# Linear attention and a mixture of experts in one kernel: states in column tiles, a third x buffer, later small loads, new lists

**Profile.** The page is one execution under the profiler, slowest core; times in us unless marked ns, Lnnn a source line. Parts: engine busy times, 40 slices in busy tenths (PEclk is TensorE's granted clock), DMA queues, the critical chain, the costliest instruction groups (busy, mean ns, idle before and its releaser), DMA issues.

```text
span 1030.2 us, 22106 instructions
## 1 busy us (share of the span) xinstructions
PE 1007.4 (98%) x8437; PEld 859.6 (83%) x8437; DVE 838.3 (81%) x1776; ACT 422.3 (41%) x750; POOL 537.6 (52%) x440
## 2 busy tenths in 40 slices
PE   6889999999999999999999999999999999999997
PEld 5768888888888888888888888888888888888886
DVE  4888888888978889898788978889888888977554
ACT  5754343434434344343434434344343434422222
POOL 5864545556354463545556345463545556343643
PEclk9999999999999999999999999999999999999999
DMA  5011425345252543425345253444424345231321
GB/s 204 3 47 57 104 63 137 66 117 110 62 144 60 137 83 105 109 58 139 67 114 111 59 142 70 135 83 104 107 64 136 66 121 114 59 107 58 102 82 42
DMA packets 235160, 96.48 MB, mean 94 GB/s; under 512 B 161712, under 2 KB 217520, under 8 KB 235056
## 3 DMA queue, kind: packets, MB, share of 16 engines
q1 hardware_dynamic: 235056, 95.07, 36.1%
HBM read 66.60 MB, written 28.44 MB: 92 GB/s over the span
## 4 chain that ended last, share of the span: by engine, by line
PE 90%; DVE 3%; ACT 2%; DMA 2%; issue 1%; POOL 1%; SPq 0%; DVEq 0%; ACTq 0%; POOLq 0%
PE bank L997 55%; PE y_bank L997 19%; PE bank L1106 6%; PE bank L1122 5%; PE bank L1093 2%; PE bank L1136 2%; PE bank L1148 1%; DMA cw_all<-in_w_qkvo 1%; DMA x_dram<-blocks 0%; DMA cw_all<-cw_dram 0%; DMA expo<-x_dram 0%; ACT wg_hi L580 0%; DVE et L965 0%; DVE x_mid L990 0%; ACT expo L641 0%
## 5 line engine op out<-in xcount | busy, mean ns | idle before, releaser
L997 PE MATMUL bank<-xt_hi,wg_hi 128*128 128x512 f32 x576 | 237.4, 412 | 3.0 <-DVE et L965 2.3
L746 POOL TENSOR_TENSOR h_lo<-et,h_hi 128x512 fp32r<-128x512 f32 x142 | 180.9, 1290 | 96.6 <-ACT h_hi L696 96.4
L997 PE MATMUL bank<-xt_lo,wg_hi 128*128 128x512 f32 x576 | 228.5, 397 | 0.0
L997 PE MATMUL bank<-xt_hi,wg_lo 128*128 128x512 f32 x576 | 228.5, 397 | 0.0
L743 POOL TENSOR_TENSOR et<-et,cw_all 128x512 f32<-128x512 f32 x124 | 163.5, 1339 | 115.1 <-DVE et L971 97.6
L871 DVE TENSOR_TENSOR scores<-bank,cst 128x512 f32<-128x512 f32 x240 | 152.6, 681 | 41.4 <-PE bank L1106 34.1
L997 PE MATMUL y_bank<-wd_hi,h_hi 128*128 128x256 f32 x576 | 165.0, 286 | 0.3 <-POOL h_lo L746 0.3
L997 PE MATMUL y_bank<-wd_hi,h_lo 128*128 128x256 f32 x576 | 161.5, 280 | 0.0
L997 PE MATMUL y_bank<-wd_lo,h_hi 128*128 128x256 f32 x576 | 161.4, 280 | 0.0
L997 PEld LDWEIGHTS bank<-xt_hi,wg_hi 128*128 128x128 f32 x576 | 108.6, 189 | 40.5 <-issue 16.8
L965 DVE SCALAR_TENSOR_TENSOR et<-et,bank 128x512 f32<-128x512 f32 x144 | 95.9, 677 | 48.7 <-ACT et L687 48.6
(11 more groups left out here) (131 smaller groups left out, 1830.5 us busy)
## 6 DMA issues: line engine op xcount, KB each, us to landing
cw_all<-cw_dram SPq DMA_DIRECT2D x124, 256.0 KB, 3.9
x_dram<-blocks SPq DMA_DIRECT2D x112, 128.0 KB, 3.3
out_y<-x_mid SPq DMA_DIRECT2D x32, 256.0 KB, 4.6
x_in<-in_x SPq DMA_DIRECT2D x15, 512.0 KB, 4.8
num_t<-x_dram SPq DMA_DIRECT2D x15, 512.0 KB, 4.1
expo<-x_dram SPq DMA_DIRECT2D x13, 512.0 KB, 4.0
...
```

The lines of the kernel that those rows point to most:

```text
L746: nc.gpsimd.tensor_tensor(h_lo[:, i % HR, :], et[:, i % ET, :], h_hi[:, i % HR, :].bitcast(f32), ALU.subtract).then_inc(h_lo_done, 1)
L997: ins = nc.tensor.matmul(dst, l, r, start=first and n == 0, stop=last and n == 2, skip_group_check=shared)
```

**Old kernel.**

| what | value |
|---|---|
| median of three runs | 1030.51 us (1029.66 to 1031.1) |
| the profiled execution's own time, and its span | 1031.95 us, 1030.2 us |
| TensorE busy, and its weight loads | 1007.4 us (98%), 859.6 us (83%) |
| VectorE, GpSimd, ScalarE busy | 838.3 us, 537.6 us, 422.3 us |
| TensorE in the first 25 us and in the last 30 us | 16.16 us and 24.39 us busy |
| TensorE from 100 to 164 us | 64.00 us busy of 64.00 us |

**Reference program.**

```python
q, k = elu(x @ Wq.T) + 1, elu(x @ Wk.T) + 1       # per head; x is the layernorm of the input
v = x @ Wv.T
# scan over the tokens:
kv_sum += k_i[:, None] * v_i[None, :]             # per head, 16 x 16
k_sum  += k_i
out_i   = (q_i @ kv_sum) / (sum(q_i * k_sum) + 1e-8)
x = x + out @ Wo.T
# experts on the layernorm of x:
y_e = (silu(x @ Wg[e]) * (x @ Wu[e])) @ Wd[e]
x = x + sum_e cw[e] * y_e + shared(x)             # cw: top 4 of 8 in the best 2 of 4 groups
```

**Change tried.** The states and the queries' product with them are computed in four column tiles of 32 instead of the whole array; a state now holds 32 columns per chunk in PSUM, which VectorE spreads to 128 columns as it masks them. A third buffer for x is added. The bias and the router's weights get an entry of their own in SyncE's list (`small`), with a semaphore of their own, which the router and the routing of the first sequence wait for. The pieces of the weights are loaded in another order, and the waits of the first sequence name the buffer that each needs. The lists of all engines and the map of pieces to PSUM banks are new; of these the list of TensorE for a middle step is shown.

```diff
-ET, HR, CW, SM, XB = 3, 3, 4, 8, 2
+ET, HR, CW, SM, XB = 3, 3, 4, 8, 3
...
 STEP = {
     "PE": """
-        up.5.3 wo.1.2 wo.0.2 down.0.3 down.1.3 scores.1.1 gate.6.3 down.2.3 gate.8.3 up.8.3 gate.7.3 up.7.3
-        up.6.3 down.3.3 state.1.1 down.4.3 scores.2.1 values.0.1 values.1.1 down.5.3 inter.0.1 inter.1.1
-        scores.3.1 gate.0.2 router.0.2 values.2.1 values.3.1 gate.1.2 up.0.2 inter.2.1 inter.3.1 gate.2.2
-        k.0.0 q.0.0 k.1.0 up.2.2 down.6.3 up.1.2 q.1.0 down.7.3 down.8.3 scores.0.0 up.4.2 v.1.0 v.0.0
-        gate.4.2 gate.5.2 state.0.0 gate.3.2 up.3.2
+        down.4.3 values.0.1 state.1.1 values.1.1 scores.2.1 down.5.3 down.3.3 scores.3.1 gate.0.2 inter.0.1
+        router.0.2 values.2.1 inter.1.1 inter.2.1 inter.3.1 values.3.1 up.0.2 gate.1.2 gate.2.2 down.7.3
+        up.1.2 q.0.0 k.0.0 k.1.0 down.6.3 up.2.2 down.8.3 q.1.0 scores.0.0 v.0.0 gate.4.2 v.1.0 up.3.2
+        gate.5.2 up.4.2 gate.3.2 state.0.0 up.5.2 wo.1.1 wo.0.1 down.0.2 down.1.2 scores.1.0 down.2.2
+        gate.6.2 gate.7.2 gate.8.2 up.6.2 up.8.2 up.7.2
         """,
...
-                    sp.dma_start(cst[:, :], consts).then_inc(small_in, 16)
+                    sp.dma_start(cst[:, :], consts).then_inc(cst_in, 16)
+                elif name == "small":
                     sp.dma_start(bias_sb[:, :], bias.partition_broadcast(P)).then_inc(small_in, 16)
                     sp.dma_start(wr[:, :, :], w_router).then_inc(small_in, 16)
...
-                        wait_split(act, KC + 3)
+                        wait_split(act, KC + (i % SM) // 2)
...
-                    nc.vector.tensor_tensor(st[:, i, :, :],
-                                            bank[BANK["state", i]][:, 0:(SUBS - 1) * P]
-                                            .rearrange("p (c n) -> p c n", n=P),
-                                            block_mask.unsqueeze(1).broadcast_to([P, SUBS - 1, P]), ALU.mult)\
+                    nc.vector.tensor_tensor(st[:, i, :, :].rearrange("p c (g n) -> p c g n", g=4),
+                                            bank[BANK["state", i]][:, 0:(SUBS - 1) * 2 * DH]
+                                            .rearrange("p (c n) -> p c n", n=2 * DH).unsqueeze(2)
+                                            .broadcast_to([P, SUBS - 1, 4, 2 * DH]),
+                                            block_mask.rearrange("p (g n) -> p g n", g=4).unsqueeze(1)
+                                            .broadcast_to([P, SUBS - 1, 4, 2 * DH]), ALU.mult)\
...
-            pe.wait_ge(small_in, 48)
+            pe.wait_ge(cst_in, 16)
...
                     for c in range(SUBS - 1):
-                        last = nc.tensor.matmul(bk[:, c * P:(c + 1) * P].rearrange("p (g t d) -> p g t d", t=2, d=DH),
-                                                k_tok[:, i, c, :], v_win[:, c, i * 4:(i + 1) * 4, 0:3:2, :],
-                                                start=True, stop=True)
+                        for g in range(4):
+                            rows = slice(32 * g, 32 * g + 32)
+                            last = nc.tensor.matmul(
+                                bk[rows, c * 2 * DH:(c + 1) * 2 * DH].rearrange("p (t d) -> p t d", d=DH),
+                                k_tok[:, i, c, rows], v_win[:, c, i * 4 + g, 0:3:2, :],
+                                start=True, stop=True, skip_group_check=True)
...
-                        last = nc.tensor.matmul(bank[BANK["o", m]][:, c * P:(c + 1) * P], st[:, m, c - 1, :],
-                                                qf[:, m, c * P:(c + 1) * P], start=False, stop=True,
-                                                skip_group_check=True)
+                        for g in range(4):
+                            rows = slice(32 * g, 32 * g + 32)
+                            last = nc.tensor.matmul(bank[BANK["o", m]][rows, c * P:(c + 1) * P], st[:, m, c - 1, rows],
+                                                    qf[:, m, c * P:(c + 1) * P], start=False, stop=True,
+                                                    skip_group_check=True)
...
                 elif name == "router":
                     wait_normal(pe, 1, b)
+                    if b == 0:
+                        pe.wait_ge(small_in, 32)
```

More of the change, by code:

```diff
@@ L43 @@
-        split.8.3 split.7.3 split.6.3 route.0.2 take.0.0 take.1.0 gate.0.2 gate.1.2 at.1.1 gate.2.2 k.0.0
-        k.1.0 q.0.0 at.0.1 q.1.0 q_split.0.0 split.0.2 v.1.0 split.2.2 v.0.0 split.1.2 gate.4.2 gate.3.2
-        gate.5.2 q_split.1.0 wide.0.0
+        take.3.2 take.2.2 split.6.3 gate.0.2 route.0.2 split.8.3 take.1.0 split.7.3 take.0.0 gate.2.2
+        gate.1.2 q.0.0 k.0.0 at.1.1 k.1.0 q_split.0.0 q.1.0 split.0.2 v.0.0 at.0.1 split.1.2 v.1.0 gate.4.2
+        split.2.2 wide.0.0 gate.3.2 gate.5.2 split.3.2 split.5.2 split.4.2 q_split.1.0 wide.1.0 gate.7.2
@@ L46 @@
+        gate.6.2 gate.8.2 ln1_apply.0.-1
         """,
     "POOL": """
-        split.2.3 weigh.3.3 weigh.4.3 weigh.5.3 rstd2.0.2 split.5.3 split.4.3 split.3.3 rstd1.0.0 weigh.6.3
-        take.2.2 take.3.2 weigh.8.3 weigh.7.3 split.8.3 split.6.3 split.7.3 take.1.0 take.0.0 qk.0.0 qk.1.0
-        split.0.2 weigh.2.2 weigh.1.2 split.1.2
+        weigh.7.3 weigh.8.3 take.3.2 take.2.2 weigh.6.3 split.6.3 split.7.3 split.8.3 take.0.0 take.1.0
+        qk.0.0 split.0.2 weigh.1.2 split.1.2 weigh.2.2 qk.1.0 split.2.2 weigh.3.2 weigh.4.2 weigh.5.2
@@ L51 @@
+        rstd2.0.1 split.5.2 split.3.2 split.4.2 rstd1.0.-1
         """,
     "DVE": """
[L53 to L56, removed]
@@ L57 @@
-        cum.1.0 blocks.2.0 q.1.0 result.0.3 mask.0.0 mask.2.0 at.0.1 mask.3.0 den.0.0 mask.1.0 den.1.0
-        state.0.0 gate.4.2 at.1.1 gate.3.2 up.4.2 up.3.2 gate.5.2 up.5.2
+        gate.6.3 gate.7.3 up.8.3 up.7.3 blocks.0.0 up.6.3 state.1.1 mask.9.1 mask.8.1 mask.10.1 mask.11.1
+        mask.14.1 mask.15.1 mask.13.1 router.0.2 mask.12.1 route.0.2 spread.0.1 gate.0.2 spread.1.1 mult.1.1
+        mult.0.1 up.0.2 gate.1.2 rank0.0.2 rank1.0.2 up.1.2 q.0.0 k.0.0 gate.2.2 cum.0.0 k.1.0 blocks.2.0
@@ L59 @@
+        up.2.2 den.0.0 mask.2.0 mask.0.0 mask.3.0 at.1.1 at.0.1 mask.1.0 q.1.0 cum.1.0 gate.4.2 result.0.3
+        den.1.0 gate.3.2 state.0.0 gate.5.2 up.4.2 up.3.2 up.5.2 wo.0.1 wo.1.1 ln2_stats.0.1 mask.6.0
+        mask.4.0 ln2_apply.0.1 blocks.1.1 mask.5.0 ln1_stats.0.-1 mask.7.0 gate.8.2
         """,
     "SP": """
-        load_x.0.0 put.1.2 get.1.2 put.0.0 get.0.0 cw_store.0.2 cw_load.1.2 cw_load.0.2 put.2.0 get.2.0
-        cw_load.2.2 cw_load.3.2 store.0.3 cw_load.4.2 cw_load.6.2 cw_load.7.2 cw_load.5.2
+        cw_load.6.3 cw_load.7.3 put.1.2 get.1.2 put.0.0 get.0.0 cw_store.0.2 cw_load.0.2 cw_load.1.2 put.2.0
@@ L63 @@
+        get.2.0 load_x.0.-1 cw_load.3.2 cw_load.5.2 cw_load.4.2 cw_load.2.2 store.0.3
         """,
@@ L66 @@
     "PE": """
[L67 to L71, removed]
@@ L72 @@
-        gate.2.0 turn.0.2 turn.1.2 values.2.1 up.0.0 inter.2.1 k.0.2 k.1.2 inter.3.1 q.0.2 values.3.1 up.1.0
-        v.1.2 v.0.2 k_turn.0.2 q.1.2 scores.0.2 up.2.0 up.4.0 gate.4.0 gate.3.0 state.0.2 up.3.0 gate.5.0
-        k_turn.1.2
+        turn.0.0 turn.1.0 warm.17.0 k.0.0 q.0.0 k.1.0 v.1.0 q.1.0 v.0.0 scores.0.0 scores.1.0 warm.8.0
+        turn.1.1 warm.10.0 turn.0.1 k_turn.0.0 k_turn.1.0 state.0.0 values.0.0 inter.0.0 scores.2.0
+        values.1.0 scores.3.0 k.0.1 q.0.1 inter.1.0 state.1.0 values.2.0 values.3.0 inter.2.0 inter.3.0
@@ new lines @@
+        scores.0.1 q.1.1 k.1.1 wo.1.0 wo.0.0 scores.1.1 v.1.1 k_turn.1.1 k_turn.0.1 v.0.1 state.0.1
+        values.0.1 scores.2.1 state.1.1 turn.3.0 inter.1.1 turn.2.0 inter.0.1 values.1.1 scores.3.1
+        router.0.0 gate.0.0 turn.0.2 turn.1.2 gate.1.0 values.2.1 inter.3.1 inter.2.1 values.3.1 up.0.0
+        q.0.2 gate.2.0 k.0.2 up.1.0 k.1.2 v.1.2 k_turn.0.2 v.0.2 q.1.2 scores.0.2 up.2.0 gate.5.0 k_turn.1.2
+        gate.4.0 gate.3.0 state.0.2 up.4.0 up.5.0 up.3.0 wo.1.1 wo.0.1 down.0.0 down.1.0 scores.1.2 down.2.0
@@ L75 @@
+        gate.6.0 gate.7.0 gate.8.0 up.8.0 up.6.0 up.7.0
         """,
     "ACT": """
[L77 to L84, removed]
+        piece.0.0 piece.1.0 turn.0.0 piece.2.0 turn.1.0 piece.4.0 piece.3.0 k.0.0 q.0.0 piece.5.0 k.1.0
@@ new lines @@
+        q_split.0.0 v.1.0 q.1.0 v.0.0 mask.3.0 mask.1.0 ln1_apply.0.1 mask.7.0 mask.5.0 piece.7.0 turn.1.1
+        turn.0.1 k_turn.0.0 k_turn.1.0 q_split.1.0 piece.6.0 piece.8.0 mask.9.0 mask.11.0 wide.0.0 mask.15.0
+        mask.13.0 wide.1.0 k.0.1 q.0.1 piece.9.0 q_split.0.1 at.0.0 at.1.0 mask.1.1 mask.3.1 q.1.1 k.1.1
+        mask.7.1 mask.5.1 k_turn.1.1 v.1.1 q_split.1.1 k_turn.0.1 v.0.1 mask.11.1 mask.9.1 turn.3.0 turn.2.0
+        mask.15.1 ln1_apply.0.2 mask.13.1 route.0.0 wide.0.1 gate.0.0 turn.0.2 turn.1.2 gate.1.0 q.0.2
@@ L85 @@
+        wide.1.1 split.0.0 gate.2.0 k.0.2 k.1.2 k_turn.0.2 v.1.2 q_split.0.2 at.0.1 v.0.2 at.1.1 q.1.2
+        split.1.0 gate.4.0 split.2.0 k_turn.1.2 gate.3.0 wide.1.2 wide.0.2 gate.5.0 q_split.1.2 split.5.0
```

(110 more changed lines are left out.)

16 lines of the change are left out of this document (8 added, 8 removed).

**After the run.** Change in run time: -1.5%.

| | before | after |
|---|---|---|
| median | 1030.49 us (1029.66 to 1031.1, 4 runs) | 1014.89 us (1014.2 to 1015.88, 4 runs) |
| ratio, 95% interval | | 0.985 (0.9833 to 0.9867) |
| span of the profiled execution | 1030.2 us | 1014.1 us |
| TensorE busy | 1007.4 us | 994.3 us |

What follows compares the result with a forecast made beforehand. TensorE, busy for 98% of the span, was taken to bound the kernel. From 1030.49 us, 16 x 0.45 = 7 us in the middle and 0.9 us at the start came off: 1023 us predicted, between 1012 and 1032 us.

Steps and rivals of the forecast that it cites:

- 7 us for the middle: TensorE's products over 16 batches: 0.45 us saved in each, 0.35 us from column tiles and 0.1 us from one switch.
- 0.9 us for the start: Start of the kernel: bias and router weights leave the issue queue's head, 2 x 0.43 us off the chain to the first product.
- nearly nothing waits in the middle: TensorE in mid-run: busy for 98% of the span, nearly nothing it does waits, so time moves with its work and the fill.
- A state was forecast to fall from 0.76 us to 0.48 us: State product on TensorE: 24 column-tiled records, taken as 0.020 us apart, replace six; 0.28 us less for each state.
- One switch of shape saved: TensorE's new list: one change of tile shape fewer per step, worth 0.1 us.
- the price of 0.11 us: Change of tile shape on TensorE: first gate record after the values lasts 0.34 us to the next, the following one 0.23 us.
- For the queries' product next to nothing was forecast: Queries' product with the states on TensorE: 24 tiled records take about 0.63 us against 0.66 us a group, nothing gained.
- The rival of the forecast: States on TensorE: weight loads cannot hide, records every 0.04 us, 0.96 us a state, about 1036 us; chance of slower 0.16.

**Why the direction was right and the size was half.**

The change made the kernel 15.6 us faster (ratio 0.985, 0.9833 to 0.9867), where 7.5 us were forecast. Two causes were separated by runs. Column tiles for the states are worth about 8 us in the new lists: with the states alone back on the whole array the kernel took 1025.22 us, ratio 0.9928. The end is worth about 5 us: the kernel before, with one store moved behind the last expert-weight loads, took 1027.44 us, ratio 0.9955, 4.6 us less, and the new lists put that store behind all but one of these loads. The traces show a third saving, 4.8 us in the fill (from TensorE's first record to the router of sequence 1), of which some 3.5 us stay with whole-array states; which waits of the new lists bring it was not isolated. The three overlap and do not add up to the whole: with whole-array states the new lists were 3.0 us slower over twelve middle steps than the old. What the new lists bring with both products on the whole array was not run.

**Step that failed: the ledger had two terms, 7 us for the middle and 0.9 us for the start, and none for the end.** The forecast said that nearly nothing waits in the middle and looked no further. But TensorE was busy for only 24.39 us of the last 30 us before the change. Of the time without work 2.35 us was one stop behind a store in SyncE's queue, and in the traced execution about 1.65 us more was lost as the granted clock read 0.53 for 3.5 us behind it. By the traces the end gained 5.7 us and the fill 4.8 us, together 10.5 us. For these stretches 0.9 us was forecast and, at 0.45 us for each of the four sequences in them, 1.8 us.

**The middle came out as forecast, 0.45 us a step (twelve middle steps took 741.4 us in the trace before and 736.0 us after), but by errors that cancel.**
- A state was forecast to fall from 0.76 us to 0.48 us, its tiled records 0.020 us apart. Both were too high. The 0.76 us came from a row of 0.91 us; 25 of the 32 groups of that trace last 0.83 us, which gives 0.66 us by the same sum. The tiled records are 0.009 us apart, and a state among the values takes 0.24 us to the next record. There the tiles bring 0.74 us, between gates only 0.15 us. Values in tiles stream 128 columns, and their distance of 0.026 us was no bound for a record of 32. The Trainium skill, in TensorE: Matmul & The Clock Gate, section The mechanism, says that products at different tile positions run at the same time and start about 4 ns apart. The trace has 9 ns and agrees in kind.
- One switch of shape saved was counted per step, 0.1 us. The lists do not save switches by count: a middle step's list has 13 changes between whole-array, row-tiled and column-tiled pieces after the change, and 11 before if whole-array states count as no change. With whole-array states the new lists were 3.0 us slower over twelve steps than the old, with tiled states 5.4 us faster. Nor was the price of 0.11 us, read at the gate behind values, one of the shape alone: a gate's first record takes 0.34 us behind a tiled state and 0.32 us behind a whole-array one. The Trainium skill, in TensorEngine Tiling (Array Packing), section Key Properties, says that a change of tiling mode drains the array. The traces agree on the way in: from a gate's record to the state's first it is 0.33 us with the state in tiles and 0.24 us on the whole array.
- For the queries' product next to nothing was forecast, 0.03 us a group. By itself it loses in tiles: between gates in the old lists it takes 0.79 us from its start to the next in tiles and 0.59 us on the whole array (worked out from the records' starts). With it on the whole array in the new lists, a run of products among the values took 2.29 us instead of 1.96 us, and the fastest of ten runs was 1020.91 us; in the old lists its tiles took the states' whole gain back (1032.87 us, ratio 1.0006, against 1027.23 us, 0.9944, for the states alone). The gain is one of shape: the tiles pay where the neighbours are column-tiled.

**The start was right in sign, and its cause is not borne out.** 0.9 us was forecast for two loads leaving the head of the queue. With them put back there the first product of the changed kernel started at 14.12 us instead of 13.97 us, 0.15 us later. The kernel took 1015.56 us, ratio 0.985, which is no different from the changed kernel within about 2 us. In the kernel before, the first product waited for the weights' low part; in the new lists it waits for x's low part.

The rival of the forecast, that a weight load of 32 columns cannot hide and records come every 0.04 us, fell: 0.009 us. The third x buffer, the order of the weights and the map of banks were not tried by themselves.
